# An MLP's second product and a gated layer's last product, turned from tokens to channels

### Which function is being tuned?

```python
x1  = attention_part(xn)                        # convolutions, linear attention, gates
x2  = x1 + dwconv(x1)
mlp = gelu(layernorm(x2) @ fc1_w + fc1_b) @ fc2_w + fc2_b      # 256 -> 1024 -> 256
h   = silu(xn @ w1 * w1_s) * (xn @ w2 * w2_s)                  # 256 -> 1024
h   = gelu(h @ h1 * h1_s); h = gelu(h @ h2 * h2_s)             # 1024 -> 1024, twice
out = x + x2 + mlp + (h @ w3) * w3_s                           # 1024 -> 256
```

### What does the change do?

fc2 and down take the weights' 128x128 blocks as stationary side and move 512 tokens. Their results, the residual and the output are by channels (128 channels x 512 tokens, twice). The bias fc2_b and the scale w3_s become one number per partition, so DVE does the scaling and the residual's addition in one operation on 128x512; POOL adds x2 to the residual in place of DVE. Down now takes a half of the channels (two quarters) at a time. The last tile takes the quarters of the second half with 256 columns. The gelu results are written in place of a_lo, and two buffers of 512 tokens take the place of three of 256.

```diff
-            def fc2(i, n):
+            def fc2(i, m, chunks=range(KH)):
...
-                    for j, (h, w) in enumerate(((h_hi, wf2_hi), (h_lo, wf2_hi), (h_hi, wf2_lo))):
-                        last = e.matmul(as_tokens(F2)[:, n, :], h[:, k, cols], w[:, k, :],
+                    for j, (w, h) in enumerate(((wf2_hi, h_hi), (wf2_hi, h_lo), (wf2_lo, h_hi))):
+                        last = e.matmul(F2[:, m, :], w[:, k, cols], h[:, k, :],
...
-                        fc2(i, 0)
-                        fc2(i, 1)
-                        fc2(i, 2)
+                        fc2(i, 0)
+                        fc2(i, 1, range(FC2_AHEAD))          # FC2_AHEAD = 4
                     if valid(i + 1):
                         norm2_back(i + 1)
...
-                        fc2(i, 3)
+                        fc2(i, 1, range(FC2_AHEAD, KH))
...
-            def down(r, k, wide):
...
+            def down(r, half, wide):
...
+                e.wait_ge(s["a_lo"], len(RESULTS) * r + 3 + half)
+                e.wait_ge(s["out_sum"], KC * r)
+                for m in range(KC):
+                    for c in range(HB):
+                        for n, v_ in enumerate((a_hi[half], a_lo[half])):
+                            last = add(down_banks[:, m, :], wd[:, half * HB + c, m * P:(m + 1) * P], v_[:, c, :], wide,
...
             def last_runs(wide):
                 for r in range(TILES):
-                    product(BLOCK_RUNS + r, 0, wide)
-                    if r >= 1:
-                        down(r - 1, 3, wide)
-                    for p in range(1, NP):
+                    if r == 1:
+                        down(0, 0, wide)
+                    for p in range(NP):
                         product(BLOCK_RUNS + r, p, wide)
-                    for k in range(3):
-                        down(r, k, wide)
-                down(TILES - 1, 3, wide)
+                        if r == 1 and p == 0:
+                            down(0, 1, wide)
+                        if r > 1 and p < 2:
+                            down(r - 1, p, wide)
+                e.wait_ge(s["a_lo"], len(RESULTS) * (TILES - 1) + 2)
+                e.wait_ge(s["out_sum"], KC * (TILES - 1))
+                last_down(1, range(HB), wide)
+                down(TILES - 1, 0, wide)
+                for h in range(2):
+                    e.wait_ge(s["a_lo"], len(RESULTS) * (TILES - 1) + 4 + h)
+                    last_down(3, range(2 * h, 2 * h + 2), wide)
...
+            def half_free(e, t, k):
+                half = RESULTS[k][0]
+                if t > BLOCK_RUNS:
+                    e.wait_ge(s["down_mm"], 2 * (t - 1 - BLOCK_RUNS) + half + 1)
...
-            def scale_half(j, half):
...
+            def add_down(j, k):
+                e.wait_ge(s["y_in"], 16 * (j + 1))
+                e.wait_ge(s["down_mm"], 2 * j + 2 + (k if j == TILES - 1 else 0))
+                e.scalar_tensor_tensor(out=yg[:, k, :], in0=down_banks[:, k, :], scalar=par("w3_s", k), in1=yg[:, k, :],
+                                       op0=ALU.mult, op1=ALU.add).then_inc(s["out_sum"], 1)
...
             def y_out(i):
-                e.tensor_tensor(y[:, i % YS], as_tokens(F2), y[:, i % YS], ALU.add).then_inc(s["i_y"], 1)
+                for k in range(KC):
+                    last = e.scalar_tensor_tensor(out=y[:, i % YS, k, :], in0=F2[:, k, :], scalar=par("fc2_b", k),
+                                                  in1=y[:, i % YS, k, :], op0=ALU.add, op1=ALU.add)
...
+            def add_x2(i):                                    # on POOL; was on DVE, from PSUM
+                pool.wait_ge(s["h_taps"], 2 * (i + 1))
+                pool.wait_ge(s["res_in"][i % YS], 16 * (i // YS + 1))
+                pool.tensor_tensor(y[:, i % YS], x2[:], y[:, i % YS], ALU.add).then_inc(s["h_x2"], 1)
...
             def load_y(j):
-                sp.wait_ge(s["out_sum"], 2 * j)
+                sp.wait_ge(s["out_stored"], 16 * KC * j)
                 sp.dma_start(yg[:], y_s[j]).then_inc(s["y_in"], 16)
```

More of the change, by code:

```diff
@@ L83 @@
 XN_BY_ACT = (2, 3, 4)
+FC2_AHEAD = 4
 FRONTED = 4
@@ L96 @@
     ("w1_s", KH), ("w2_s", KH), ("h1_s", KH), ("h2_s", KH), ("z_low", 1), ("z_sign", 1),
+    ("fc2_b", KC), ("w3_s", KC),
 ):
@@ L242, in program @@
     x = t["x"].rearrange("g (s p) c -> g p s c", p=P)
-    out = t["out"].rearrange("g (s p) c -> g p s c", p=P)
+    out, x_channels = t["out"], t["x_channels"]
     rows, consts, w_gated = t["rows"], t["consts"], t["w_gated"]
@@ L280, in program @@
         cst = keep("cst", [P, N_KEPT - P])
-        kb, fc2_bias, down_scale = (keep(n, [P, C]) for n in ("kb", "fc2_bias", "down_scale"))
+        kb = keep("kb", [P, C])
         w1p, w2p = keep("w1p", [P, KC]), keep("w2p", [P, KC])
@@ L364, in program @@
         hf = place("hf", [P, 2, TOK], RG + 32768)
-        y = place("y", [P, YS, SUB, C], RD + 32832)
+        y = place("y", [P, YS, KC, TOK], RD + 32832)
         late_raw = [place(f"late_raw{i}", [P, 2, PIECE], at_) for i, at_ in enumerate((RG + 53248, RG + 36864))]
@@ L384, in program, with of_tokens, result @@
         p1s, u2, u4 = (place(n, [P, HB, HT], RG + 24576 + 4096 * i) for i, n in enumerate(("p1s", "u2", "u4")))
[L385 to L388, removed]
+        uf = place("uf", [P, KH, TOK], RG + 36864)
+        tf = [place(f"tf{i}", [P, HB, HT], RG + 53248 + 4096 * i) for i in range(2)]
+        silu2 = place("silu2", [P, 2, TOK], RG + 61440)
         c11 = place("c11", [P, HB, HT], RG + 65536)
-        wd_ = place("wd", [P, 2, PIECE], RG + 69632, F32R)
+        wd_ = place("wd", [P, 2, PIECE], RG + 69664, F32R)
         wd = wd_[:].rearrange("p a n -> p (a n)").rearrange("p (k n) -> p k n", k=KH)
[L392 to L395, removed]
+        a_hi = [place(f"a{i}_hi", [P, HB, TOK], RA + 32 + 8192 * i, F32R) for i in range(2)]
+        a_lo = [place(f"a{i}_lo", [P, HB, TOK], at_, F32R) for i, at_ in enumerate((RA + 16416, RG + 61440))]
+        last_results = [place(f"r{i}", [P, HB, TOK], at_) for i, at_ in enumerate((RA + 16416, RG + 61440))]
         results = (c11, p1s, u4, u2)
-        ot = place("ot", [P, SUB, C], wo_at)
+        yg = place("yg", [P, KC, TOK], wo_at)
+        def of_tokens(buf, tokens):
+            return buf[:, :, tokens * HT:(tokens + 1) * HT]
+        def result(t, k):
+            if t < BLOCK_RUNS:
+                return results[k][:]
+            half, tokens = RESULTS[k]
+            return of_tokens(last_results[half], tokens)
         def quarter(buf, half, tokens):
@@ L493, in result_free @@
                 e.wait_ge(s["h_saved"][k], H_BEFORE + 16 * t)
-            elif t > BLOCK_RUNS:
-                e.wait_ge(s["a_lo"], len(RESULTS) * (t - 1 - BLOCK_RUNS) + k + 1)
+        def half_free(e, t, k):
+            half = RESULTS[k][0]
+            if t > BLOCK_RUNS:
+                e.wait_ge(s["down_mm"], 2 * (t - 1 - BLOCK_RUNS) + half + 1)
+            if t == BLOCK_RUNS:
+                e.wait_ge(s["up_mm"], KH * TILES)
+                e.wait_ge(s["gated"], KH * TILES)
+                e.wait_ge(s["h_saved"][0], H_BEFORE + 16 * BLOCK_RUNS)
         def gelus(t, k):
@@ L705, in load_y @@
             def load_y(j):
-                sp.wait_ge(s["out_sum"], 2 * j)
+                sp.wait_ge(s["out_stored"], 16 * KC * j)
                 sp.dma_start(yg[:], y_s[j]).then_inc(s["y_in"], 16)
             def store(j):
[L710 to L713, removed]
+                for k in range(KC):
+                    sp.wait_ge(s["out_sum"], KC * j + k + 1)
+                    sp.dma_start(out[j][:, k, :], yg[:, k, :]).then_inc(s["out_stored"], 16)
             def start_second_half():
@@ L753, in _ @@
             sp.dma_start(cst[:], consts[:, P:N_KEPT]).then_inc(s["cst_in"], 16)
-            for n, row in enumerate((kb, fc2_bias, down_scale)):
-                sp.dma_start(row[:], rows[:, n * C:(n + 1) * C]).then_inc(s["cst_in"], 16)
+            sp.dma_start(kb[:], rows).then_inc(s["cst_in"], 16)
             sp.wait_ge(s["gate_mm"], 1)
@@ L887, in _ @@
             store(TILES - 1)
-            sp.wait_ge(s["out_stored"], 16 * 2 * TILES)
+            sp.wait_ge(s["out_stored"], 16 * KC * TILES)
         @block.gpsimd
@@ L1011, in _ @@
                     clip_k(i - 1)
[L1014 to L1017, removed]
+            def add_x2(i):
+                pool.wait_ge(s["h_taps"], 2 * (i + 1))
+                pool.wait_ge(s["res_in"][i % YS], 16 * (i // YS + 1))
+                pool.tensor_tensor(y[:, i % YS], x2[:], y[:, i % YS], ALU.add).then_inc(s["h_x2"], 1)
             def late_sums2(n):
@@ L1041, in _ @@
                     inverse_deviation(i + 1, "h", "h_applied")
+                    add_x2(i + 1)
                 front("e", i, "after_num1")
@@ L1052, in _ @@
                 late_sums2(n)
[L1053 to L1062, removed]
         @block.scalar
@@ L1338, in conv3_centre @@
                 e.wait_ge(s["h_tok"], i)
+                e.wait_ge(s["h_x2"], i)
                 if i == 0:
@@ L1375, in _ @@
```

(146 more changed lines are left out.)

22 lines of the change are left out of this document (6 added, 16 removed).

### What did one profiled run look like?

How to read it: one execution, slowest core, us unless ns; L and a number is a source line. 1 busy time by engine, 2 the same in 40 slices (tenths; PEclk the granted TensorE clock), 3 DMA queues, 4 the chain that set the end, 5 groups by cost and what they waited for, 6 DMA issues and landing times.

```text
span 1037.1 us, 17189 instructions
## 1 busy us (share of the span) xinstructions
PE 1003.7 (97%) x6628; PEld 900.4 (87%) x6628; DVE 750.3 (72%) x965; ACT 603.2 (58%) x875; POOL 239.8 (23%) x221
## 2 busy tenths in 40 slices
PE   3999999999999999999999999999999999999998
PEld 3778887888777788888899989989999999999998
DVE  6884688544647869988876586876878977877665
ACT  4778667667526375566655555555547554665444
POOL 3344255232603100000000131331301322112210
PEclk9999999999999999999999999999999999999999
DMA  8989715868686645534302773325593323222310
GB/s 309 415 251 341 242 67 204 299 186 246 216 336 205 206 140 201 183 102 155 130 21 82 262 266 102 102 82 183 179 380 132 123 82 123 92 82 84 111 42 22
DMA packets 68802, 181.20 MB, mean 175 GB/s; under 512 B 5056, under 2 KB 26176, under 8 KB 65088
## 3 DMA queue, kind: packets, MB, share of 16 engines
q1 hardware_dynamic: 68720, 180.08, 50.2%
HBM read 122.39 MB, written 66.06 MB: 182 GB/s over the span
## 4 chain that ended last, share of the span: by engine, by line
PE 70%; DVE 6%; issue 4%; ACT 3%; DMA 1%; POOL 0%; DVEq 0%; ACTq 0%
PE pr L2295 43%; PE pr L207 13%; PE pr L2491 9%; PE pr L2442 1%; DVE xp_lo L2023 1%; DMA h_s<-u 1%; PE pr L200 1%; PE pr L2273 1%; PE pr L193 1%; ACT u L1448 1%; DVE x L1574 1%; PE pr L2435 0%; PE pr L2424 0%; DMA h_s<-silu 0%; DVE u L2029 0%
## 5 line engine op out<-in xcount | busy, mean ns | idle before, releaser
L2295 PE MATMUL pr<-xp_hi,wb 128*128 128x256 f32 x1344 | 315.7, 280 | 1.9 <-DVE u L2029 0.9
L2295 PE MATMUL pr<-xp_lo,wb 128*128 128x256 f32 x1344 | 315.0, 279 | 0.0
L2295 PEld LDWEIGHTS pr<-xp_hi,wb 128*128 128x128 f32 x1344 | 252.0, 187 | 4.0 <-issue 4.0
L2295 PEld LDWEIGHTS pr<-xp_lo,wb 128*128 128x128 f32 x1344 | 253.2, 188 | 0.0
L2295 PE MATMUL pr<-u_hi,ring 128*128 128x512 f32 x256 | 102.4, 400 | 1.8 <-POOL u_lo L952 1.0
L2295 PE MATMUL pr<-u_lo,ring 128*128 128x512 f32 x256 | 100.0, 391 | 0.0
L1432 ACT CAST xp_hi<-tf 128x1024 fp32r<-128x1024 f32 x48 | 50.3, 1048 | 56.3 <-PE pr L2295 19.9
L2023 DVE TENSOR_TENSOR xp_lo<-tf,xp_hi 128x1024 fp32r<-128x1024 f32 x48 | 61.8, 1288 | 19.5 <-ACT xp_hi L1432 19.4
L2491 PE MATMUL pr<-wf_hi,h_hi 128*128 128x256 f32 x256 | 74.5, 291 | 0.0
L2491 PE MATMUL pr<-wf_lo,h_hi 128*128 128x256 f32 x256 | 71.5, 279 | 0.0
L2491 PE MATMUL pr<-wf_hi,h_lo 128*128 128x256 f32 x256 | 71.4, 279 | 0.0
(11 more groups left out here) (232 smaller groups left out, 2491.0 us busy)
## 6 DMA issues: line engine op xcount, KB each, us to landing
ring<-w_s SPq DMA_DIRECT2D x42, 512.0 KB, 7.4
uf<-h_s SPq DMA_DIRECT2D x16, 1024.0 KB, 5.2
wb<-s_s SPq DMA_DIRECT2D x8, 1024.0 KB, 9.4
wb<-w_s SPq DMA_DIRECT2D x6, 1024.0 KB, 10.6
vw<-v_s SPq DMA_DIRECT2D x8, 514.0 KB, 7.6
xt<-x SPq DMA_DIRECT2D x8, 512.0 KB, 6.6
xn_s<-xh SPq DMA_DIRECT2D x8, 512.0 KB, 8.4
stage<-w_gated SPq DMA_DIRECT2D x2, 2048.0 KB, 13.3
```

The costliest lines, as they stand in the source:

```text
L2295: return e.matmul(bank, w.bitcast(dt), v_.bitcast(dt), start=first, stop=last, skip_group_check=True)
```

### How fast was the old version?

| | |
|---|---|
| time, median of 3 runs | 1039.01 us (1038.29 to 1039.53) |
| the profiled execution: span | 1037.1 us |
| PE busy | 1003.7 us (97%) |
| DVE / ACT / POOL busy | 750.3 / 603.2 / 239.8 us |
| PE in the stretch 840 to 1000 us | busy 160.00 of 160.00 us, granted clock 1.00 |
| fc2 (line 2491), first to last start | 390.2 to 595.6 us, 3 x 256 matmuls |
| down, matmuls | 2 x 256 |
| the end, start and length: last down matmul; DVE scaling; DVE addition | 1032.68 (0.27); 1033.06 (0.69); 1033.79 (0.69) us |

### What was predicted before the run?

PE, busy 97% of the span, was taken to bound the kernel on both sides. Terms: -3.5 - 1.7 + 1.8 - 0.8 = -4.2 us; allowing a little for small waits, 1035.2 us, range 1032.0 to 1038.5.

### Faster or slower?

The edit hardly moved the run time (+0.3%).

| | before | after |
|---|---|---|
| time, median of 7 runs | 1039.53 us (1037.47 to 1040.70) | 1042.40 us (1040.16 to 1043.97) |
| after / before | | 1.003, 95% interval 1.0020 to 1.0041 |
| span of the profiled execution | 1037.1 us | 1038.3 us (of a run of 1040.16 us) |
| head: up to the first fc1 matmul | 376.2 us | 374.3 us |
| MLP stage: from there to the first matmul of the gated layers' runs | 219.5 us | 223.1 us |

The kernel became slower by 0.3%. The profiled execution of after was the shortest of its seven, and its head is 1.9 us shorter than that of before, in a stretch that the change hardly touches; in the seven traces of this study heads lie between 374.3 and 376.6 us. So the stages are compared by their lengths. One stage got longer by much, the MLP's, by 3.6 us; the last runs and the end got 0.4 and 0.6 us shorter, the gated layers 0.5 us longer.

The account below looks back on a forecast made before the run.

Parts of the forecast that it names:

- The move of the x2 addition from VectorE to GpSimd: MLP stage: DVE's x2 addition moves to POOL, said to be idle enough there; 0 us.
- the gain of the wide matmuls: fc2 and down: each narrow pair made wide gives back some 0.009 us; minus 3.5 us for fc2, minus 1.7 for down.
- The late start of down: After the first h2 run: down waits 3.0 us for its third quarter's low part; plus 1.8 us net.
- Later h2 runs: Down in later runs: a product ahead leaves the quarter about 3.7 us more, so no wait expected.
- The rival of the prediction: In-place buffers and DVE's later add_down make every h2 run wait about 1 us, 8 in all: 1042 us; slower 0.10.
- The end: Kernel's end: one DVE operation replaces two of 0.69 us each in series, and store rows are longer; minus 0.8 us.

### Why was the prediction wrong?

**The main cause.** The kernel was forecast some 4 us faster (1035.2 us) and became 2.9 us slower (1042.40 after 1039.53 us). The move of the x2 addition from VectorE to GpSimd made it slower. The prediction put it at zero, as GpSimd has time to spare. It has, but in 7 of 8 tiles its addition of 2.43 us starts some 0.06 us ahead of a tiny VectorE operation on the path of the second layer norm (nb_h, the norm's offsets), which then takes 2.39 us instead of 0.17. ScalarE applies the norm about 2 us later, and TensorE, for which the old slack was just enough, waits: for the normalised tokens in the last two MLP tiles (0.63 and 0.73 us) and once for the attention part's low half (0.96 us), which VectorE also makes later. With shorter ones, TensorE's waits in the MLP stage (from the first fc1 matmul to the gated layers) came to 3.3 us after 0.2, and the stage grew from 219.5 to 223.1 us. With one wait added, so that GpSimd starts the addition only after nb_h, nb_h took 0.16 us, the stage 219.5 and the kernel 1038.17 us, 0.9987 of before: 4.2 us back. The addition then held back another VectorE operation with two inputs in SBUF (a sum in the attention part, 2.50 to 2.81 us instead of 1.23), for which TensorE had slack.

The Trainium skill's page "SBUF — State Buffer", section "Who interferes with whom", says that a VectorE instruction with two SBUF inputs contends with a GpSimd instruction that reads SBUF. Its section "SBUF: two separate sides" says that whichever of the two starts first holds the shared ports for its whole length. The traces agree in both directions: nb_h, with two SBUF inputs, ends with GpSimd's addition (543.68 and 543.66 us); where VectorE's check of 1.23 us began first, GpSimd's addition took 3.25 us instead of 2.43. A VectorE operation with one input in PSUM kept its 1.23 us beside the same addition. The addition that VectorE made before had one input in PSUM, and filled a wait of VectorE for GpSimd.

**The second step that failed, of like size: the gain of the wide matmuls.** The prediction took the 0.2265 us of fc1's 512-column matmuls for fc2 and down as well and put the gain at 3.5 and 1.7 us. fc2's came out at 0.2332 us in the first tile, 0.0024 under a narrow pair, so some 384 x 0.0024 = 0.9 us; down's at 0.2333, a narrow pair's 0.2336, so nothing: 0.9 us in place of 5.2. fc1's price holds for two operands that start at the same byte modulo 64; those of fc2 and down start 32 bytes apart. With the weights moved by 32 bytes and nothing else, both went at 0.2273 to 0.2287 us and the kernel took 1039.66 us, 2.7 less than after. In the kernel before, the same move made the narrow matmuls slower (fc2 0.1178 to 0.1199 us, the kernel 1.0023 of before). So before had its 256-column matmuls in their better place, and the change kept the 32 bytes where 512 columns lose by them.

**Both together.** With the later addition and the moved weights the kernel took 1035.95 us, 0.9962 of before. That is close to the 1035.2 us of the forecast, by a kernel that differs from the changed one in a wait and two addresses. The nearness is in part luck: against before, the MLP stage gave 1.3 us where fc2 was to give 3.5, and the h2 runs gave 1.9 where they were to lose 0.1.

**The late start of down.** The prediction put a wait of 3.0 us at the start of the first down, for the third quarter's low part, and a net cost of 1.8 us. The wait is there, 2.42 us. The h2 runs, wait and wide matmuls together, were forecast to change by 1.8 - 1.7 = +0.1 us and changed by -0.4 (with the product ahead of them, 276.0 to 275.6), but not by these terms: down's gain of 1.7 was missing, and the net cost did not come. The second run's first product begins as early as in before (32.5 us after the first run's, 32.6 in before). In before, the first runs had waits of 0.74, 0.93 and 0.22 us ahead of products and quarters; the trace of after shows none in the h2 runs behind the 2.42 us. From the second run's first product to the third run's, before took 35.96 us, 2.3 more than its 288 matmuls at 0.1168 us, and after 29.91 us, just what its 224 narrow and 16 wide matmuls come to. The prediction left out that these 2.3 us of before would go. That is read from the two traces and was not tried by itself.

**What held.** Later h2 runs show no wait for quarters, as a product stands ahead of down. The rival of the prediction, a wait of 1 us in every run, did not come. The end became 0.6 us shorter (forecast: 0.8), with one VectorE operation in place of two in series.

### What carries over to other kernels?

Before work is moved to an idle GpSimd, look at which small VectorE operations come right behind its start: one that reads two operands from SBUF can wait for the whole GpSimd instruction, and it may stand on the path. Here one more wait, which put the large operation behind the small one, gave 4.2 us back; it also moved the block to the next such operation, so that one is to be looked at too. A matmul's price is best taken from a matmul with the same shape and the same place of its operands: when the moving size is changed, the addresses are to be tried anew. Where a change loses by 0.3%, stage lengths in the two traces can show where to look for the part that lost.

### What did the runs show of the hardware?

The distance between fp32r matmuls depended on where the two operands lie in a partition, modulo 64 bytes:

| columns | 32 bytes apart | same place |
|---|---|---|
| 256 (fc2; down) | 0.1178; 0.1167 to 0.1173 us | 0.1199; 0.1177 to 0.1180 us |
| 512 (fc2; down) | 0.2332; 0.2333 us | 0.2279; 0.2273 to 0.2287 us |

The mean granted clock of these executions was 0.999 to 1.000, the level of 2.4 GHz. Only one shift, by 32 bytes, was tried. In the kernel before it took the operand of fc2 that moves from a multiple of 64 to 32 bytes past one and that of down the other way round, and both became slower, so there it is the relation of the two operands that counts. For 512 columns fc1 says the same: both its operands start at a multiple of 64, and it goes at 0.2265 us, while the faster fc2 and down have both operands 32 bytes past one. The page "SBUF — State Buffer" of the Trainium skill, section "Who interferes with whom", gives TensorE two independent read ports, one for the weights and one for what moves. Read so, the relative place of the two would not be expected to matter; here a move of one of them by 32 bytes changed the distance by some 1 to 2.6%, and the measurement decides. Why the better place is another one for 256 than for 512 columns, no run here tells.
